# Batch 0's input loaded first, two thirds of its projections placed inside the first two head groups, an earlier point for the input's transposes, and five head buffers

**Trace summary.** One profiled execution on the slowest core, in us unless ns is written; L12 is line 12 of the kernel. 1 busy time (PEld: TensorE's weight loads), 2 busy tenths in 40 slices (PEclk: granted clock), 3 DMA queues, 4 the chain that ended last, 5 costly groups with the idle time before them and its releaser, 6 DMA issues.

```text
span 2457.3 us, 38223 instructions
## 1 busy us (share of the span) xinstructions
PE 1996.7 (81%) x14330; PEld 1114.8 (45%) x14330; DVE 1338.4 (54%) x2616; ACT 1183.2 (48%) x2287; POOL 724.2 (29%) x1045
## 2 busy tenths in 40 slices
PE   5578786787786778786878856639999999999998
PEld 3213322622232612232622213627776777777776
DVE  4476663886574796575687725813333433334332
ACT  2289893297783287783378953302121212212121
POOL 1064401355441346441254621431111111111111
PEclk8679997878997878897878877869999999999999
DMA  3344310165430155330053220072224224221211
GB/s 116 108 117 135 122 49 14 34 166 154 138 111 13 34 147 167 129 124 22 1 143 126 88 71 1 27 258 32 35 35 104 32 34 110 32 35 31 32 32 22
DMA packets 194531, 195.52 MB, mean 80 GB/s; under 512 B 123030, under 2 KB 158426, under 8 KB 194410
## 3 DMA queue, kind: packets, MB, share of 16 engines
q1 hardware_dynamic: 168298, 111.19, 16.7%
q0 software_dynamic: 24512, 78.04, 11.7%
q10 hardware_dynamic: 1600, 4.72, 0.6%
HBM read 83.51 MB, written 88.36 MB: 70 GB/s over the span
## 4 chain that ended last, share of the span: by engine, by line
PE 56%; DVE 17%; ACT 10%; DMA 7%; issue 7%; SPq 1%; POOL 1%; DVEq 0%; ACTq 0%; POOLq 0%
PE ps L1298 16%; PE ps L1313 15%; PE ps L1118 6%; ACT ps L863 6%; PE ps L1142 4%; PE ps L1129 4%; ACT E L871 4%; PE ps L1050 3%; DVE mn L1553 3%; DVE E L1686 3%; PE ps L1043 3%; DVE st L1357 2%; DMA tT<-xg_d 2%; DMA ks<-qk_d 1%; PE ps L1225 1%
## 5 line engine op out<-in xcount | busy, mean ns | idle before, releaser
L1553 DVE TENSOR_REDUCE mn<-ps 128x1 f32<-128x1024 f32 x384 | 467.5, 1220 | 168.2 <-PE ps L1129 165.0
L989 ACT ACTIVATE h<-ps,b1T 128x256 f32<-128x256 f32 x408 | 171.3, 471 | 661.9 <-PE ps L1298 661.9
L863 ACT ACTIVATE ps<-ps,mn 128x1024 f32<-128x1024 f32 x384 | 422.1, 1099 | 88.3 <-DVE mn L1553 88.0
L871 ACT ACTIVATE E<-ps 128x1024 f32<-128x1024 f32 x384 | 396.9, 1034 | 125.9 <-PE ps L1142 120.9
L1298 PE MATMUL ps<-tT,w1s 128*128 128x256 f16 x3672 | 410.2, 274 | 46.9 <-DMA tT<-xg_d 46.9
L1298 PEld LDWEIGHTS ps<-tT,w1s 128*128 128x128 f16 x3672 | 360.8, 98 | 94.6 <-DMA tT<-xg_d 47.8
L1313 PE MATMUL ps<-w2s,h 128*128 128x384 f16 x2448 | 403.4, 326 | 0.0
L1129 PE MATMUL ps<-ks,qs 96*128 96x512 f16 x768 | 269.0, 438 | 130.0 <-ACT ps L863 93.3
L1142 PE MATMUL ps<-qs,ks 119*128 119x512 f16 x768 | 267.5, 434 | 95.8 <-ACT E L871 63.6
L1313 PEld LDWEIGHTS ps<-w2s,h 128*128 128x128 f16 x2448 | 239.5, 98 | 154.6
L814 POOL DMA_INDIRECT out_dram<-yo,meta x68 | 106.1, 1560 | 688.1 <-DVE yo L1751 625.9
(11 more groups left out here) (228 smaller groups left out, 2106.9 us busy)
## 6 DMA issues: line engine op xcount, KB each, us to landing
qk_d<-stg SPq DMA_DIRECT2D x72, 256.0 KB
at<-in_L_ffn_w_dram POOLq DMA_DIRECT2D x24, 768.0 KB, 5.7
w_d<-at POOLq DMA_DIRECT2D x48, 384.0 KB, 3.5
qs<-qk_d SPq DMA_DIRECT2D x48, 192.0 KB, 2.9
ks<-qk_d SPq DMA_DIRECT2D x48, 192.0 KB, 4.1
w1s<-w_d POOLq DMA_DIRECT2D x6, 1152.0 KB, 7.0
w2s<-w_d POOLq DMA_DIRECT2D x6, 1152.0 KB, 12.5
xb<-in_x_dram SPq DMA_DIRECT2D x4, 1536.0 KB, 8.7
```

What stands on the lines that cost most here:

```text
L863: nc.scalar.activation(scratch, scratch, ACT.Exp, bias=mn[r % 2][:, k:k + 1], scale=-1.0, accum_out=rsum[r % 2][:, k:k + 1]).then_inc(exps ...
L871: nc.scalar.activation(E[:, t, :], p2_slot.rearrange("p a n -> p (a n)"), ACT.Exp, scale=-1.0, accum_out=csum[:, t:t + 1]).then_inc(probs, 1)
L989: last = nc.scalar.activation(h32[:, o, :], bank(q % 3)[:, (o % 2) * TT:(o % 2 + 1) * TT], ACT.Gelu, bias=b1T[:, e * FO + o:e * FO + o + 1 ...
L1553: nc.vector.tensor_reduce(mn[r % 2][:, k:k + 1], p1_slots[g % 2].rearrange("p a n -> p (a n)"), axis=AX.X, op=ALU.min).then_inc(maxima, 1)
```

**Starting point.**

| what | value |
|---|---|
| median of three runs | 2460.01 us |
| profiled execution | 2459.14 us, span 2457.3 us |
| busy: TensorE / VectorE / ScalarE / GpSimd | 1996.7 / 1338.4 / 1183.2 / 724.2 us |
| TensorE busy and granted clock, 40 to 60 us | 18.59 us, 1.00 |
| TensorE, 80 to 100 us | 5.05 us, 0.70 |
| TensorE, 100 to 120 us | 11.15 us, 0.50 |
| TensorE, 120 to 140 us | 12.15 us, 0.50 |
| TensorE, 180 to 200 us | 18.18 us, 1.00 |
| VectorE busy, 100 to 120 and 120 to 140 us | 14.36 and 19.15 us |

**Computes.**

```python
def _L0_conv_ref(x, W_qkv, W_proj, W_gp):        # x is layer-normalised; N = 1024, 12 heads of 32
    qkv = x.reshape(B, N, C) @ W_qkv.T
    q, k, v = jnp.split(qkv, 3, axis=-1)         # each to (B, 12, N, 32)
    attn = jax.nn.softmax(jnp.einsum('bhnd,bhmd->bhnm', q, k) * scale, axis=-1)
    gw = q_all @ W_gp.T                          # q_all: all heads' q of a token, 384 wide
    oh = jax.nn.one_hot(jnp.argmax(gw, axis=-1), 20)
    G = jnp.einsum('bng,bmg->bnm', oh, oh)       # same group or not
    Gh = ...                                     # heads 0-5: G, heads 6-11: 1 - G
    attn = attn * Gh
    attn = attn / (attn.sum(axis=2, keepdims=True) + 1e-08)
    return einsum('bhnm,bhmd->bhnd', attn, v) ... @ W_proj.T
...
x = x + conv(_ln_c(x));   t = t + ffn(_ln_t(t))            # layer 0
x = x + conv1(_ln_c(x));  t = t + experts(_ln_t(t))        # layer 1: box sums, then 4 experts, top 2
```

**Patch.** Batch 0's x is loaded ahead of the weights, in two halves; its norm and its six transposes come ahead of the weights' preparation on every engine. Of its query and key items four (those of heads 0 to 3) stay ahead of the first group, and eight, the gate item, the mask item and the eight value items go into the steps of groups 0 and 1 (`FIRST_PE`). `staged` becomes one semaphore for each four heads. The mask is stored and loaded at step 14. There are five head buffers instead of four, and a head is loaded two groups ahead. The transposes of the next batch's input wait for the gate's scores of the batch before (`gate_pos(b - 2, 0) + 1`) instead of the item after them, the ranks. In later batches three value items come ahead of the mask item.

```diff
-I_O = I_G + 1
-I_V = I_O + 1
-NS = I_V + N_V
+I_O = I_G + 4
+NS = I_G + 2 + N_V
+FIRST = I_QK + 4
-HB = 4
+HB = 5
+def side_bank_of(b, n):
+    if b > 0:
+        return 7
+    return n if n < FIRST and n < 8 else n - 8 if n < FIRST else 4 + (n - FIRST) % 4
...
     for n in range(N_T, NS):
-        if n == I_O:
-            s += 3
...
+FIRST_PE = {s: (FIRST + s,) for s in range(8)}
+FIRST_PE.update({8: (I_G,), 9: (I_G + 1, I_G + 2), 10: (I_G + 3,), 12: (I_O, I_O + 1), 13: (I_O + 2, I_O + 3),
+                 14: (I_O + 4, I_O + 5)})
...
# SyncE
+                if b == 0:
+                    for hf, loaded in enumerate((x_half_loaded, x_loaded)):
+                        sl = slice(hf * (NT // 2), (hf + 1) * (NT // 2))
+                        sp.dma_start(xn[:, sl, :], x_v[0, :, sl]).then_inc(loaded, 16)
+            load_x(0)
             sp.dma_start(wnat, W_qkv.rearrange("(o p) c -> p o c", p=P)).then_inc(loaded_weights, 16)
...
-                if hh == 0:
-                    sp.wait_ge(staged, (b + 1) * 16 * NSTG)
+                if hh % 4 == 0:
+                    sp.wait_ge(staged[hh // 4], (b + 1) * 16 * NSTG)
...
# turn_input
                 if i == 0:
-                    sp.wait_ge(side_made, side_pos(b, N_T))
+                    sp.wait_ge(side_made, NS if b == 1 else gate_pos(b - 2, 0) + 1)
...
             load_residual(0)
-            for j in (0, 3, 1, 4, 2, 5):
-                stage(0, j)
+            stage(0, 0)
+            stage(0, 3)
             load_head(0)
-            store_mask(0)
+            load_head(1)
...
-                        if k == 0 and r + 1 < NHEADS:
-                            load_head(r + 1)
-                        if k == 0 and r < NHEADS:
+                        if k == 0 and r + 2 < NHEADS:
+                            load_head(r + 2)
+                        if k == 0 and 2 <= r < NHEADS:
                             load_mask(r)
+                        if b == 0 and s in (5, 9):
+                            stage(0, (s - 1) // 4)
+                            stage(0, 3 + (s - 1) // 4)
+                        if b == 0 and s == 14:
+                            store_mask(0)
+                            load_mask(0)
+                            load_mask(1)
...
# TensorE, in a step of a group (VectorE and ScalarE evict the items one step later)
                         if g + 1 < end1:
                             p1(g + 1)
+                        if b == 0 and s in FIRST_PE:
+                            for n in FIRST_PE[s]:
+                                side_item(0, n)
                         if b + 1 < B and s in SIDE_PE:
                             side_item(b + 1, *SIDE_PE[s])
+                        if g == LAG * NT:
+                            pe.wait_ge(side_free, NS)
...
# VectorE: the item's eviction, and the choice of groups
+                        if b == 0 and s - 1 in FIRST_PE:
+                            for n in FIRST_PE[s - 1]:
+                                side_evict(0, n)
+                        if b == 0 and s in (10, 11):
+                            group_choice(0, s - 9)
```

More of the change, by code:

```diff
@@ L61 @@
 LAG = 2
-HB = 4
+HB = 5
 OB = 2
-NSTG = 18
-NCST = 31
+NSTG = 6
+NCST = 32
 NW_LOADS = 10
@@ L96, in has_hi, with v_tile @@
     return n < I_G
+def v_tile(n):
+    return n - I_G - 1 if n < I_O else n - I_G - 2
+def side_bank_of(b, n):
+    if b > 0:
+        return 7
+    return n if n < FIRST and n < 8 else n - 8 if n < FIRST else 4 + (n - FIRST) % 4
 def side_pos(b, n):
@@ L346, in build @@
         fc1_parts = sem("fc1_parts")
+        x_half_loaded = sem("x_half_loaded")
         x_loaded = sem("x_loaded")
@@ L359, in build @@
         post_free = sem("post_free")
-        staged = sem("staged")
+        staged = [sem(f"staged{i}") for i in range(CC)]
         groups = sem("groups")
@@ L451, in _ @@
         def _(sp):
[L452 to L463, removed]
-            def load_x(b):
-                sp.dma_start((xn if b == 0 else at)[:, :, :], x_v[b]).then_inc(x_loaded, 16)
+            def load_x(b):
+                if b == 0:
+                    for hf, loaded in enumerate((x_half_loaded, x_loaded)):
+                        sl = slice(hf * (NT // 2), (hf + 1) * (NT // 2))
+                        sp.dma_start(xn[:, sl, :], x_v[0, :, sl]).then_inc(loaded, 16)
+                else:
+                    sp.dma_start(at[:, :, :], x_v[b]).then_inc(x_loaded, 16)
             def load_residual(b):
@@ L477, in stage @@
                 for r, part in enumerate((0, 0, 1) if qk == 0 else (0, 1, 0)):
-                    sp.dma_start(qk_d[b % 2, qk, h0:h0 + 4, r], stg[part][:, j, :]).then_inc(staged, 16)
+                    sp.dma_start(qk_d[b % 2, qk, h0:h0 + 4, r], stg[part][:, j, :]).then_inc(staged[j % 3], 16)
             def store_mask(b):
@@ L566, in _ @@
             load_x(0)
+            sp.dma_start(wnat, W_qkv.rearrange("(o p) c -> p o c", p=P)).then_inc(loaded_weights, 16)
+            sp.dma_start(pnat, W_proj.rearrange("(o p) c -> p o c", p=P)).then_inc(loaded_weights, 16)
+            sp.dma_start(gnat, W_gp).then_inc(loaded_weights, 16)
+            sp.dma_start(fnat, c_fc_1.rearrange("(o p) i -> p o i", p=P)).then_inc(loaded_weights, 16)
+            sp.dma_start(cpn, c_proj_1).then_inc(loaded_weights, 16)
+            sp.dma_start(gwn[:, :, :], gate_w.rearrange("(c p) e -> p c e", p=P)).then_inc(loaded_weights, 16)
+            sp.dma_start(c2b[:, :], c_fc_2.to_broadcast([P, KJ])).then_inc(loaded_weights, 16)
+            sp.dma_start(cp2b[:, :], c_proj_2.rearrange("j a -> a j").to_broadcast([P, KJ])).then_inc(loaded_weights, 16)
+            sp.dma_start(gbb[:, :], gate_b.rearrange("(a e) -> a e", a=1).to_broadcast([P, NE])
+                         ).then_inc(loaded_weights, 16)
+            sp.dma_start(bnat, b1.rearrange("e (o p) -> (e o) p", p=P)).then_inc(loaded_weights, 16)
             load_residual(0)
-            for j in (0, 3, 1, 4, 2, 5):
-                stage(0, j)
+            stage(0, 0)
+            stage(0, 3)
             load_head(0)
-            store_mask(0)
+            load_head(1)
             for b in range(B):
@@ L830, in _, with rsqrt_start @@
             table()
+            ch = Chain(act, act_steps)
+            def rsqrt_start(count):
+                act.wait_ge(variances, count)
+                ch.step(nc.scalar.activation(lnv[:, :], ve[:, :], ACT.Ln))
+                nc.scalar.activation(y0[:, :], lnv[:, :], ACT.Exp, scale=-0.5).then_inc(rsqrt_guess, 1)
+            rsqrt_start(norm_count(0, 0))
+            for n in range(N_T):
+                hf, c = n // CC, n % CC
+                act.wait_ge(side_made, n + 1)
+                nc.scalar.activation(xT[0][:, c, hf * 512:(hf + 1) * 512], bank(n), ACT.Copy).then_inc(side_hi, 1)
             for n, (dst, src) in enumerate(prep_items):
@@ L836, in _ @@
             nc.scalar.activation(gw16[0][:, :, :], gwn[:, :, :], ACT.Copy, scale=SW).then_inc(prep_hi, 1)
-            ch = Chain(act, act_steps)
-            def rsqrt_start(count):
-                act.wait_ge(variances, count)
-                ch.step(nc.scalar.activation(lnv[:, :], ve[:, :], ACT.Ln))
-                nc.scalar.activation(y0[:, :], lnv[:, :], ACT.Exp, scale=-0.5).then_inc(rsqrt_guess, 1)
             def side_hi_item(b, n):
-                src = bank(n % 8) if b == 0 else side_bank
+                src = bank(side_bank_of(b, n))
                 if n == I_QK and b > 0:
-                    act.wait_ge(staged, b * 16 * NSTG)
+                    for c in range(CC):
+                        act.wait_ge(staged[c], b * 16 * NSTG)
                 act.wait_ge(side_made, side_pos(b, n) + 1)
[L851 to L857, removed]
+                j, hf = qk_item(n)
+                nc.scalar.activation(stg[0][:, j, hf * 512:(hf + 1) * 512], src, ACT.Copy,
+                                     scale=(QSCALE if j < 3 else 1.0) / (SX * SW)).then_inc(side_hi, 1)
             def e1(r, k):
@@ L880, in logs_of @@
                 nc.scalar.activation(lnr[h % 2][:, :], rsum[h % 2][:, :], ACT.Ln).then_inc(logs, 1)
[L882 to L885, removed]
+            for n in range(N_T, FIRST):
+                side_hi_item(0, n)
             for b in range(B):
@@ L893, in _ @@
                             logs_of(r - 1)
+                        if b == 0 and s - 1 in FIRST_PE and has_hi(FIRST_PE[s - 1][0]):
+                            side_hi_item(0, FIRST_PE[s - 1][0])
                         if b + 1 < B and s in SIDE_EV and has_hi(SIDE_EV[s]):
@@ L996, in _ @@
             pe.wait_ge(constants, NCST)
+            for n in range(N_T):
+                hf, c = n // CC, n % CC
+                if c == 0:
+                    pe.wait_ge(input_normed, 4 * (hf + 1))
+                for tt in range(4):
+                    last = nc.tensor.transpose(bank(n)[:, tt * P:(tt + 1) * P], xn[:, 4 * hf + tt, c * P:(c + 1) * P],
+                                               ident[:, :])
```

(78 more changed lines are left out.)

**Estimate beforehand.** Batch 0 was taken as one serial chain up to 100 us, then head groups paced by VectorE, ScalarE and TensorE in turns. The sum was 2460 - 24 (start) - 14 (transposes) = 2422 us, 80% range 2404 to 2442 us.

**Effect.** Change in run time: -0.42%.

In 20 runs each the kernel went from 2463.93 us (2456.8 to 2474.22 us) to 2454.6 us (2438.18 to 2465.8 us): a ratio of 0.9958, 95% interval 0.9943 to 0.9973. That is 9.3 us saved where 38 us were forecast, outside the range given. The profiled execution has a span of 2452.7 us, with busy times within 6 us of before on every engine. The two profiled executions lie only 4.6 us apart in span (2457.3 and 2452.7 us), so a lead read from their traces comes out some us smaller at the end than the one of the medians.

A forecast was written before the change was run, and what follows sets the result against it.

The forecast's parts named there:

- 24 us gained at the start: Batch 0's start: second scores at about 110 us instead of 134.0 us, as products move into the first two head groups.
- 14 us gained at the transposes of the input: Inputs of batches 2 and 3: waiting for the gate's scores, eight steps earlier, frees about 7 us each.
- The rival that was named: First two groups take 85 us at half clock with queued transfers; kernel about 2475 us; slower by over 0.5%: 0.02.
- First projections at 33 us, first scores at 55 us: Batch 0's start, x first: query and key products 9 us earlier; first scores near 55 us instead of 100.45 us.
- The moved products stretch the two groups from 34 to 52 us, with 3 us of waiting behind them: First two head groups: step about 3.2 us instead of 2.1 us; 3 us waiting for the mask, stored behind twelve stores.
- The danger named, half clock: First two head groups: moved products might keep TensorE at half clock, 3.9 us for an item instead of 1.95 us.

**Why the prediction was wrong.**

**The direction was right, the size was not.** Forecast were 38 us saved (2422 us); measured were 9.3 us (2463.93 to 2454.6 us, ratio 0.9958). The step that failed is the unspoken one of the sum, that 24 us gained at the start and 14 us gained at the transposes of the input all reach the end. The one cause that runs show is a wait outside the region that the sum looked at. From batch 1 on, SyncE's load of heads 0 to 7 stands waiting for GpSimd's sixth chunk of expert weights, and two more groups' loads and logarithms stand behind it in SyncE's order. The change does not shorten GpSimd's chain of six chunks, so what the attention gained became in part a longer stand: in batch 1, 23.3 us (687.00 to 710.27 us) where it had been 17.6 us (700.15 to 717.71 us), and the attention's lead fell from 15.3 us at head 22 to 7.7 us at head 25. With only that load moved behind the group loop the kernel took 2437.0 us; with the same move the kernel before took 2456.2 us. The load's place thus cost 17.6 us after the change and 7.6 us before it, and took 10 us, give or take 8, of the 28.7 us that are missing. The other 19 us were lost without it, inside the head groups, as told below. The profile before had a hint at the stand, SyncE issuing nothing between 700.15 and 717.71 us.

**The rival that was named came half true.** It had the later waits only change place, under the condition that the moved products keep TensorE at half clock and that transfers queue, and it put the kernel at 2475 us. The half clock did not come, and the kernel did not become slower; but a gain ahead of a wait that merely grew is what happened in batch 1.

**First projections at 33 us, first scores at 55 us: the first right, the second 6 us too early.** They came at 30.9 and 61.4 us. The last of the six stores was issued at 47.2 us (38.68 + 8.50), 3 us earlier than assumed, but from there to the first scores it took 14.2 us where the forecast left 5: the head's load could go out only at 57.8 us, when the stores had landed. The kernel before had the same 14.3 us, from 86.14 us (47.10 + 39.04) to 100.45 us, in the rows that the forecast was made from. The landing was the term that was mis-sized.

**The moved products stretch the two groups from 34 to 52 us, with 3 us of waiting behind them: about right.** From the first to the second scores it took 113.2 - 61.4 = 51.8 us, the wait included, where 55 us were forecast. The groups' own products ended at 108.7 us, after 47.3 us, so a step took about 3.0 us where 3.2 was forecast; then TensorE waited 4.5 us. TensorE did not stay at 1.2 GHz (granted clock 0.50 before): with the products it was busy 18.6 of 20 us at a clock of 0.84. The danger named, half clock, did not come.

**A gain of 24 us at the second scores: slightly too large.** It was 20.8 us: 6.4 us lost at the first scores, 4.7 us won back in the groups, 1.5 us more of waiting. The wait was put down to the mask, and it ended with the mask's load; but that load is behind the logarithms in SyncE's order, and these were late. It took 11.2 us from the start of the store of head 0's logarithms (95.72 us) to the start of their load (106.89 us), behind twelve stores of queries and keys, where the kernel before took 1.4 us (124.46 to 125.89 us). It passed while TensorE still had products to do, until 108.7 us; what was left to wait for then, up to 113.2 us, were the loads of the logarithms and of the mask. The Trainium skill (DMA: Bandwidth & Descriptors, "Two DMAs through the same engine are not ordered") states that within one queue of a DMA engine descriptors start in order. The two numbers agree with that. Of the lead, 22.6 us at head 3, 17.4 us were left at head 12; no run shows why.

**The earlier transposes, 7 us in each of two batches: wrong.** They gave more than that at once: at the first head behind them the lead rose by 11.4 us (16.1 to 27.6 us) in batch 1 and by 10.8 us (7.7 to 18.6 us) in batch 2. Neither held. In batch 1 the lead was down to 15.3 us at head 22, still ahead of the stand, and in batch 2 to 4.9 us at head 34, also ahead of it. With the load moved in both kernels it was the same: 14.7 us at head 15, 24.9 at head 16, 16.5 at head 25; 16.7 us at head 27, 26.0 at head 28, 15.3 at head 37. In batch 2 a part is seen in the logarithms of head 33, which took 11.5 us from their store to their load where the kernel before took 5.2 us. In batch 1 the load of head 18's took 7.16 us to issue at 589.69 us, beside GpSimd's scatter of rows (574 to 604 us) and behind three stores, and TensorE then did nothing from 600 to 605 us, by the window of the kernel after (its length, busy time of TensorE, weight loads, VectorE, ScalarE and GpSimd, granted clock, DMA share, GB/s):

```profile
600.00:605.00 5.00, 0.00 (x0) 0.00 (x0) 0.00 (x0) 0.00 (x0) 0.59 (x1) 0.73 0.53 156
```

But the kernel before lost nearly as much with that head, 14.5 us from the start of the store to the end of the load's issue against 15.4 us, so this collision is no new one and explains only a small part. GpSimd's chunks took longer in batch 2 with the earlier transposes, 181.7 us from the first chunk loaded to the last stored against 175.7 us with the old wait put back. In batch 1 it was 184.4 against 173.9 us, but two other kernels with the earlier transposes (the load moved behind the loop, and the mask stored first) took 175.0 and 174.8 us there. Putting the old wait back gave 2447.6 us instead of 2454.6 us, and 2444.2 instead of 2437.0 us where SyncE does not stand: opposite signs, neither clear of the runs' scatter. Of the 14 us forecast, the runs support none with the load in its place, and some 7 us at the medians with it moved.

**What is settled and what is open.** That the stand takes back time is shown twice: moving the load gave 17.6 us (10 us more than the same move gives the kernel before), and leaving out GpSimd's scaling of the chunks, with the load in its place, gave 10 us (2444.3 us, no stand; its interval, 0.9882 to 0.9941, lies just under that of the kernel after, 0.9943 to 0.9973). That second test was not made on the kernel before. That the mask's store behind the stand was the cause is excluded: with the mask stored first the kernel had the same ratio, 0.9959. How long the stand is varies between executions: in batch 1 it was 23.3 us in the trace of the kernel after and 12.2 us in that of the kernel with the mask stored first. The other 19 us of the missing 28.7 are accounted for by single traces rather than by runs: about 7 us of the start's 24 us (17.4 us left at head 12), and about 12 of the transposes' 14 us, since with the load moved in both kernels the one with the change is 17.2 us ahead at head 12 and 15.3 us at head 47. The two kernels with the load moved, with and without the earlier transposes, would divide it otherwise: 7 us for the transposes, and so 12 us for the start. This stays open, and so does the cause: that scatter, stores, logarithms and chunks delay each other is read from the traces, and no run took any of them away. The fifth head buffer and the new order of the value items were not tried alone.

**What to carry to other kernels.**

Before adding up gains at the start of a long pipeline, look in every engine's own timeline for the places where it already stands still for work that the change does not speed up: here SyncE, which issues in program order, standing 17 us for GpSimd. A gain ahead of such a place can end as a longer stand, and a load that waits for a slow helper belongs behind everything that does not need it (here worth 17.6 us). When work is moved earlier, ask with which transfers it will now share the queues: a store of 8 KB (128 x 32 fp16) behind stores of 256 KB took 11 us instead of 1.4 us. And ask from which row the time to landing is read: the 14 us from the last store to the first scores were the same before and after.

**What the runs showed of the hardware.**

A stretch of SyncE's issues is no measure of when the data is there: six stores of 256 KB were issued in 8.5 us, and all had landed only 10.6 us after that. Issue itself can slow when much is in flight: three small loads of logarithms took 2.06 us to issue at 550.34 us and 7.16 us at 589.69 us, behind three stores and next to the scatter; next to the scatter without such stores just ahead, the kernel before took 2.04 us for them, also at 589.74 us. And the granted clock was 0.85 from the first to the second scores, where it had been 0.50, with TensorE busy for 43.7 of 53 us instead of 18.1 of 34 us. So some 32 us of moved TensorE work (16 + 3 + 12.8 us at full clock) lengthened this stretch by only 18 us (33.6 to 51.8 us): it filled idle time, and it ran at more than half clock.
